# Fetching the row that ends a node's sum in the next partition by one gather, in a two-layer graph network

**Profile.** The page is one execution under the profiler, slowest core; times in us unless marked ns, Lnnn a source line. Parts: engine busy times, 40 slices in busy tenths (PEclk is TensorE's granted clock), DMA queues, the critical chain, the costliest instruction groups (busy, mean ns, idle before and its releaser), DMA issues. The chain is left out here.

```text
span 2101.4 us, 32884 instructions
## 1 busy us (share of the span) xinstructions
PE 1573.9 (75%) x7148; PEld 1134.1 (54%) x7148; DVE 1373.7 (65%) x5103; ACT 952.2 (45%) x2708; POOL 1194.0 (57%) x1543
## 2 busy tenths in 40 slices
PE   0787797697513888882799999996988773788873
PEld 0454454454312777772355555555877772666652
DVE  4445444545379877772999999997750002999995
ACT  0445444545302765561233333333444440677775
POOL 3777777777202777776855554513777774343440
PEclk9856656756655655555799999997999995888886
DMA  2555555555201433331232222213555442778872
GB/s 72 166 178 171 177 179 170 180 176 173 93 2 56 130 114 116 108 111 34 78 102 92 101 93 94 99 69 111 173 163 159 155 135 91 242 256 262 265 254 104
DMA packets 156418, 289.19 MB, mean 138 GB/s; under 512 B 25387, under 2 KB 79015, under 8 KB 156379
## 3 DMA queue, kind: packets, MB, share of 16 engines
q1 hardware_dynamic: 110466, 181.00, 26.6%
q0 software_dynamic: 31424, 56.55, 10.0%
q10 hardware_dynamic: 14488, 51.22, 6.2%
HBM read 168.16 MB, written 128.38 MB: 141 GB/s over the span
## 5 line engine op out<-in xcount | busy, mean ns | idle before, releaser
L523 POOL DMA_INDIRECT gathered<-in_x,idx x392 | 373.1, 952 | 116.3 <-issue 108.3
L1170 PE MATMUL ps_p_m<-bases_sb,gathered_t_m 128*128 128x512 f32 x784 | 362.2, 605 | 5.6 <-DVE odd_m L1240 5.6
L1062 POOL DMA_INDIRECT x_table<-x_s,idx_s x197 | 198.7, 1009 | 70.7 <-issue 70.1
L1446 POOL DMA_INDIRECT delta_table<-delta_s,idx_s x197 | 196.7, 998 | 73.1 <-issue 73.1
L1127 POOL DMA_INDIRECT gathered_m<-x_table,idx_m x196 | 203.3, 1037 | 60.0 <-issue 59.0
L1751 POOL TENSOR_TENSOR rows<-rows,a_all_o 128x1024 f32<-128x1024 f32 x49 | 117.5, 2401 | 208.5 <-DMA rows<-delta_table 184.4
L1170 PEld LDWEIGHTS ps_p_m<-bases_sb,gathered_t_m 128*128 128x128 f32 x784 | 143.2, 193 | 150.6 <-issue 129.6
L631 DVE SCALAR_TENSOR_TENSOR q_sb<-rel_att_all,ew_sb,ps_q 128x128 f32<-128x128 f32 x196 | 55.1, 343 | 249.7 <-PE ps_kv L575 249.4
L774 PE MATMUL ps_f_s<-head_s,ident 128*128 128x128 f32 x784 | 156.2, 362 | 72.5 <-ACT head_s L766 72.2
L1240 DVE SCALAR_TENSOR_TENSOR even_m<-ps_p_m,coef_g_m,even_m 128x128 f32<-128x128 f32 x588 | 200.2, 341 | 13.5 <-ACT odd_m L1207 13.4
L606 ACT ACTIVATE xout<-xin,shift,rstd 128x128 f32<-128x128 f32 (+1 forms) x392 | 156.1, 480 | 112.5 <-DVE shift L641 112.5
(11 more groups left out here) (291 smaller groups left out, 3346.5 us busy)
## 6 DMA issues: line engine op xcount, KB each, us to landing
xd_s<-xd_kept SPq DMA_DIRECT2D x98, 256.0 KB, 4.1
xin<-in_x SPq DMA_DIRECT2D x48, 512.0 KB, 4.8
x_table<-xout ACTq DMA_DIRECT2D x48, 512.0 KB
delta_table<-zeros_m SPq DMA_DIRECT2D x48, 512.0 KB
xg_s<-x_table SPq DMA_DIRECT2D x48, 512.0 KB, 4.3
rows<-x_table SPq DMA_DIRECT2D x48, 512.0 KB, 4.5
rows<-delta_table SPq DMA_DIRECT2D x48, 512.0 KB, 6.2
out<-rows ACTq DMA_DIRECT2D x48, 512.0 KB, 6.2
```

The costliest lines, as they stand in the source:

```text
L523: nc.gpsimd.indirect_dma_start(out=ends[:, s, e, j, :], out_offset=None, in_=m["x"][:, :], in_offset=bass.IndirectOffsetOnAxis(ap=idx[:, s ...
L1062: nc.gpsimd.indirect_dma_start(out=m["x1_table"][:, :], out_offset=bass.IndirectOffsetOnAxis(ap=idx[:, s4, j:j + 1], axis=0), in_=x1[:, s4 ...
L1170: last = mm(ps_p[:, j % 2, half, :, :], s_t, m["bases_sb"][:, half * 512:(half + 1) * 512], start=True, stop=True)
L1446: nc.gpsimd.indirect_dma_start(out=m["delta_table"][:, :], out_offset=bass.IndirectOffsetOnAxis(ap=idx[:, s4, j:j + 1], axis=0), in_=delta ...
```

**Starting point.**

| what | value |
|---|---|
| median of the timed runs | 2101.96 us |
| span of the profiled execution | 2101.4 us |
| TensorE, VectorE, ScalarE, GpSimd busy over the span | 75%, 65%, 45%, 57% |
| sum stage of layer 0, the window 655 to 965 us: TensorE, VectorE, ScalarE, GpSimd busy | 251.50, 223.41, 185.48, 221.59 us |
| the same window: granted TensorE clock, DMA share, GB/s | 0.53, 0.35, 111 |
| sum stage of layer 1, the window 1500 to 1750 us: TensorE, VectorE, ScalarE, GpSimd busy | 192.97, 49.87, 102.75, 184.98 us |
| the same window: granted TensorE clock, DMA share, GB/s | 0.95, 0.45, 143 |
| load of 256 KB by the DMA queue of the sync engine, issue to landing (median) | 4.1 us |

**Reference program.**

```python
# layer 0: attention weights w, values val
h = jax.ops.segment_sum(w[..., None] * val, dst, num_segments=N)
x = _layernorm(x + relu(h))
# layer 1: softmax weights e, relation messages src_r
accum = jax.ops.segment_sum(e[:, None] * src_r, edge_dst, num_segments=n)
ft = accum * norm + w_bias + x @ w_loop
ft = gamma * (ft - ft.mean(0)) / sqrt(ft.var(0) + eps) + beta
x = _layernorm(x + relu(ft))
```

**Modification.**

`pick_heads` on ScalarE and `add_heads` on TensorE go, in both layers. Each finished group of sums is written to a DRAM table by the sync engine's queue (256 KB a group), and before the last group's scatters GpSimd issues one indirect DMA that fetches one row for each partition: the one at which its first node ends, or a row of zeros. VectorE adds it to what `carried_by` gives. Setup computes the 128 row numbers. (Cut to its core.)

```diff
+            nc.gpsimd.iota(step_i[:, :], pattern=[[1, T]], base=1, channel_multiplier=0)
+            nc.gpsimd.iota(part_i[:, :], pattern=[[0, 1]], base=0, channel_multiplier=T + 1)
...
+            cp(part[:, 1:2], part_i[:, :])
+            link(cp(t1[:, 0:T], step_i[:, :]))
+            link(tt(t1[:, 0:T], t1[:, 0:T], head_end[:, :], ALU.mult))
+            link(nc.vector.reduce_sum(part[:, 0:1], t1[:, 0:T], AX.X))
+            link(tt(part[:, 0:1], part[:, 0:1], part[:, 1:2], ALU.add))
+            link(cp(m["head_idx"][:, :], part[:, 0:1]))
...
+def fetch_heads(nc, m, head, landed):
+    nc.gpsimd.indirect_dma_start(
+        out=head[:, :], out_offset=None, in_=m["sums_table"].rearrange("p t d -> (p t) d"),
+        in_offset=bass.IndirectOffsetOnAxis(ap=m["head_idx"][:, 0:1], axis=0),
+    ).then_inc(landed, 16)
...
 # sum_layer0, sync engine
+            def keep(t):
+                sp.wait_ge(s_sum, SUMS * (t.g + 1))
+                sp.dma_start(m["sums_table"][:, ds(1 + G * t.g, G), :], rows[:, ds(1 + G * t.g, G), :])\
+                    .then_inc(s_kept, 16)
...
                 if t:
                     load(t)
+                if pp:
+                    keep(pp)
...
 # sum_layer0, VectorE, TensorE, ScalarE
+            dve.wait_ge(s_head, 16)
-            link(nc.vector.tensor_copy(rows[:, FIX, :], ps_f[:, 0:D]))
+            link(nc.vector.tensor_tensor(rows[:, FIX, :], ps_f[:, 0:D], head[:, :], ALU.add))
...
-                    pe.wait_ge(head_ready[p.slot()], p.uses() + 1)
-                    add_heads(nc, m, ps_f, head[:, p.slot(), :, :]).then_inc(head_used[p.slot()], 1)
...
-                    pick_heads(nc, m, p, head[:, p.slot(), :, :]).then_inc(head_ready[p.slot()], 1)
...
 # sum_layer0, GpSimd
+            def step(t):
+                if t.last:
+                    pool.wait_ge(s_kept, 16 * (NG + 1))
+                    fetch_heads(nc, m, head, s_head)
+                scatter(t, G * t.g, G)
...
 # sum_layer1: the same keep and fetch; ScalarE and the fix turn
-                pick_heads(nc, m, t, head[:, s, :, :]).then_inc(head_ready[s], 1)
+                nc.scalar.activation(m["scrap"][:, 4 + s4:5 + s4], m["eps_col"][:, :], ACT.Copy)
...
+            nc.vector.tensor_tensor(rows[:, FIX, :], ps_f[:, 0:D], head[:, :], ALU.add).then_inc(s_fix, 1)
...
-            nc.vector.tensor_scalar(delta[:, f4, 0, 0:D], ps_f[:, 0:D], valid[:, T:T + 1], None, ALU.mult)\
+            nc.vector.tensor_scalar(delta[:, f4, 0, 0:D], rows[:, FIX, :], valid[:, T:T + 1], None, ALU.mult)\
```

More of the change, by code:

```diff
@@ L131, in program @@
     xd_kept = [nc.dram_tensor(f"xd_kept{n}", [P, T + n, D], F32).ap() for n in range(2)]
+    sums_table = nc.dram_tensor("sums_table", [P, T + 1, D], F32).ap()
     ctx = ExitStack()
@@ L161, in program @@
         scatter_idx = sb("scatter_idx", [P, T + G], I32)
+        head_idx = sb("head_idx", [P, 1], I32)
         ew_sb = sb("ew_sb", [P, T])
@@ L169, in program @@
         eps_col = sb("eps_col", [P, 1])
-        scrap = sb("scrap", [P, 4])
+        scrap = sb("scrap", [P, 8])
         wq_sb = sb("wq_sb", [D, D])
@@ L295, in setup @@
         iota_i = sb("iota_i", [P, RELS], I32)
+        step_i = sb("step_i", [P, T], I32)
+        part_i = sb("part_i", [P, 1], I32)
+        part = sb("part", [P, 2])
         equal = sb("equal", [P, T + 1])
@@ L795, in sum_layer0 @@
         x1 = sb("x1", [P, 4, G, D])
-        head = sb("head", [P, 2, G, D])
+        head = sb("head", [P, D])
         st = sb("st", [P, 2, G, 6])
@@ L813, in sum_layer0 @@
                               "hot_sb", "coef_ps", "coef_done"))
-        head_ready, head_used = sems("head_ready"), sems("head_used")
+        s_kept, s_head = sems("kept", 1)[0], sems("head", 1)[0]
         xd_in, xd_used, sent = sems("xd_in", 4), sems("xd_used", 4), sems("sent", 4)
@@ L835, in save, with step @@
                 sp.dma_start(m["xd_kept"][1][:, ds(col, n), :], x1[:, s4, 0:n, :]).then_inc(saved[s4], 16)
-            def step(t, _, __, ppp):
+            def keep(t):
+                sp.wait_ge(s_sum, SUMS * (t.g + 1))
+                sp.dma_start(m["sums_table"][:, ds(1 + G * t.g, G), :], rows[:, ds(1 + G * t.g, G), :])\
+                    .then_inc(s_kept, 16)
+            def step(t, _, pp, ppp):
                 if t:
                     load(t)
+                if pp:
+                    keep(pp)
                 if ppp:
                     save(ppp, G * ppp.g, G)
+            sp.dma_start(m["sums_table"][:, 0, :], rows[:, 0, :]).then_inc(s_kept, 16)
             in_turns(sp, lambda t: step(*t.back(3)), peeled=2)
@@ L977, in step @@
                         .then_inc(hot_turned[s], 1)
-                if p:
-                    pe.wait_ge(head_ready[p.slot()], p.uses() + 1)
-                    add_heads(nc, m, ps_f, head[:, p.slot(), :, :]).then_inc(head_used[p.slot()], 1)
                 if ppp:
@@ L989, in step @@
                     turn_rows(pp)
-            nc.tensor.matmul(ps_f[:, 0:D], ident[:, :], rows[:, 0, :], start=True, stop=False, skip_group_check=True)
             in_turns(pe, lambda t: step(*t.back(3)), peeled=2)
@@ L995, in _ @@
             pe.wait_ge(s_sum, SUMS * NG)
-            nc.tensor.matmul(ps_f[:, 0:D], m["carried_by"][:, :], rows[:, T, :], start=False, stop=True,
-                             skip_group_check=True).then_inc(s_carried, 1)
+            nc.tensor.matmul(ps_f[:, 0:D], m["carried_by"][:, :], rows[:, T, :], start=True, stop=True)\
+                .then_inc(s_carried, 1)
             step(*turns[1])
@@ L1030, in step @@
                     normalise(pp, G)
-                if p:
-                    act.wait_ge(head_used[p.slot()], p.uses())
-                    act.wait_ge(s_sum, SUMS * (p.g + 1))
-                    pick_heads(nc, m, p, head[:, p.slot(), :, :]).then_inc(head_ready[p.slot()], 1)
                 if ppp:
@@ L1066, in scatter @@
                     ).then_inc(sent[s4], 16)
-            in_turns(pool, lambda t: scatter(t, G * t.g, G))
+            def step(t):
[3 more added lines that the diff above has]
+                scatter(t, G * t.g, G)
+            in_turns(pool, step)
             scatter(FIX_TURN, T, 1)
@@ L1324, in sum_layer1 @@
         ps_g, ps_xd, ps_dd, ps_f = ps("ps_g"), ps("ps_xd"), ps("ps_dd"), ps("ps_f")
-        head_ready, head_used, x_in, grammed = (sems(n) for n in ("head_ready", "head_used", "x_in", "grammed"))
+        x_in, grammed = sems("x_in"), sems("grammed")
+        s_kept, s_head, s_fix = (sems(n, 1)[0] for n in ("kept", "head", "fix"))
         xd_in, summed, masked, sent = sems("xd_in", 4), sems("summed", 4), sems("masked", 4), sems("sent", 4)
@@ L1340, in load, with keep, step @@
                 sp.dma_start(xd[:, s4, :, :], m["xd_kept"][1][:, ds(G * t.g, G), :]).then_inc(xd_in[s4], 16)
-            in_turns(sp, load)
+            def keep(t):
+                sp.wait_ge(s_sum, G * (t.g + 1))
+                sp.dma_start(m["sums_table"][:, ds(1 + G * t.g, G), :], rows[:, ds(1 + G * t.g, G), :])\
+                    .then_inc(s_kept, 16)
+            def step(t, _, pp):
+                if t:
+                    load(t)
+                if pp:
+                    keep(pp)
+            in_turns(sp, lambda t: step(*t.back(2)))
+            for turns in behind_last(2):
+                step(*turns)
             sp.wait_ge(summed[f4], n4)
@@ L1364, in body @@
                 last.then_inc(grammed[s], 1)
-                pe.wait_ge(head_ready[s], u + 1)
-                add_heads(nc, m, ps_f, head[:, s, :, :]).then_inc(head_used[s], 1)
                 products(t)
@@ L1387, in body @@
             def body(t):
-                s, u, s4, u4 = t.slot(), t.uses(), t.slot(4), t.uses(4)
-                act.wait_ge(head_used[s], u)
+                s4, u4 = t.slot(4), t.uses(4)
                 act.wait_ge(sent[s4], 16 * G * u4)
@@ L1424, in _ @@
             dve.wait_ge(s_carried, 1)
+            dve.wait_ge(s_head, 16)
+            nc.vector.tensor_tensor(rows[:, FIX, :], ps_f[:, 0:D], head[:, :], ALU.add).then_inc(s_fix, 1)
             dve.wait_ge(sent[f4], 16 * G * n4)
             dve.wait_ge(summed[f4], n4)
+            dve.wait_ge(s_fix, 1)
             nc.vector.tensor_copy(delta[:, f4, 0, D:D + 1], valid[:, T:T + 1])
-            nc.vector.tensor_scalar(delta[:, f4, 0, 0:D], ps_f[:, 0:D], valid[:, T:T + 1], None, ALU.mult)\
+            nc.vector.tensor_scalar(delta[:, f4, 0, 0:D], rows[:, FIX, :], valid[:, T:T + 1], None, ALU.mult)\
                 .then_inc(masked[f4], 1)
@@ L1450, in scatter, with step @@
                     ).then_inc(sent[s4], 16)
-            in_turns(pool, lambda t: scatter(t, G * t.g, G))
+            def step(t):
+                if t.last:
+                    pool.wait_ge(s_kept, 16 * (NG + 0))
+                    fetch_heads(nc, m, head, s_head)
+                scatter(t, G * t.g, G)
+            in_turns(pool, step)
             scatter(FIX_TURN, T, 1)
```

**Estimate beforehand.** GpSimd, issuing indirect DMAs, was taken to pace both sum stages. Gathers +2.7, fix column +1, writes +1, setup 0 and layer 1's earlier start -1.2 summed to +3.5 us, giving 2105.5 us, within 2100 to 2113 us.

**After the run.** About level: a run takes 0.47% more time than it did.

The changed kernel took 2109.24 us (median of 6 runs, 2104.7 to 2112.08) against 2101.18 us for the kernel before (median of 6, 2094.75 to 2104.53): a ratio of 1.0047, 95% interval 1.0027 to 1.0066. The forecast was 2105.5 us. The profiled execution of the changed kernel has a span of 2103.7 us and is one of its shorter runs, so single stages are compared here, and whole times only over many runs.

A forecast was written before the change was run, and what follows sets the result against it.

The forecast's parts named there:

- GpSimd sets the pace, and the removed work is off the path: Both sum stages: GpSimd paces them, so taking out 156.2 us of head matmuls and the ScalarE copies shortens no group.
- Two gathers, +2.7 us: Sum stages: one added gather on GpSimd in each layer, 1.37 us each, fully on the path, +2.7 us together.
- Layer 1 starts 1.2 us earlier: Layer 1's first group: without the 1.28 us copies ahead of its mask, GpSimd can start about 1.2 us earlier.
- The fix column waits for the gather, +1 us: Layer 0's fix turn: its chain now waits for the gather; 0 to 3 us more show, say 1; layer 1, 0.
- The setup operations, 0: Setup: the added operations fit into the 2.51 us for which VectorE waits for a DMA, costing 0.
- The writes, +1 us: Sum stages: 98 writes of 256 KB compete with scatters' packets; indirect DMAs 0.5% dearer would be 2 us; taken as 1.
- The way to a faster kernel by less work on TensorE and ScalarE: Sum stages: clock and memory traffic ease, indirect DMAs 1009 towards 970 ns, kernel near 2096 us; faster by over 0.2%: 0.12.

**Why the kernel became slower, and what the forecast had right and wrong.**

**Main cause.** The 98 writes of the running sums to DRAM, 256 KB each. Added alone to the kernel before they made it 0.33% slower (2107.08 against 2099.52 us, interval 0.17 to 0.49%); taken out of the changed kernel, with both gathers left in, they took the slowdown of 0.47% with them (2099.12 against 2099.52 us, interval -0.22 to +0.12%). In the profiled executions they cost only in layer 0's sum stage, which grew from 305.5 to 312.8 us from first to last scatter when they alone were added, and went back to 305.3 us when the same 98 writes carried a sixteenth of the bytes.

**How they cost.** Not by making GpSimd wait: with the writes alone its idle time before the scatters stayed at 70 us (70.7 before, 70.2 with them). GpSimd's instructions themselves grew, because they are held when they start in the course of a VectorE operation with two inputs in SBUF, above all the two of 512 columns: a scatter of 0.97 us took 1.41 us when VectorE needed another 0.57 us. The Trainium skill, page "SBUF — State Buffer", section "Who interferes with whom", says that GpSimd and VectorE share a port pair and that the later one blocks until the other's instruction ends. The traces agree for VectorE operations with two inputs in SBUF, with a duration of about 0.85 us plus the rest of VectorE's operation, and at the same rest of some 0.2 us operations with one such input left the scatters at 0.97 to 1.02 us where those with two made 1.03 to 1.11 us. The same section says that a `tensor_tensor` with two inputs in SBUF contends with GpSimd's reads, and yet that a probe saw it not stall a DMA issued by GpSimd. Here it does stall one (the weighing, a tensor_tensor, starts at 801.73 for 0.68 us; the scatter issued at 801.89 took 1.38 us), and the measurement decides for this kind: these scatters are indirect, with their row numbers in SBUF. Whether reading those is what is held, no run here separates.

The way from the writes to the holds is measured too. With the full writes the last row of a group of scatters landed a median 2.1 to 2.5 us after the fourth scatter instead of 1.25 us. ScalarE starts 0.18 us after that landing, so in the median it started a group's rows 0.9 to 1.4 us after the first scatter of GpSimd's group instead of 0.22 us; VectorE follows ScalarE, and its operations met GpSimd's instructions more often or with a longer rest: the time by which these exceeded their undisturbed length rose from 9.9 us to 17.5 us with the writes alone, 7.6 us for a stage that grew by 7.3. With VectorE's wide operations cut into four parts the changed kernel's scatters fell back from 1027 to 1009 ns and the stage from 311.1 to 308.5 us, although the writes and ScalarE's late start stayed. By itself the whole kernel's time did not show that cut (2102.77 us, ratio to the kernel before 0.9998 to 1.0046), so this step rests on the stage of one profiled execution. In the changed kernel layer 0 lost 4.3 us beyond the gather: GpSimd was busy for 2.9 us more and idle for 1.4 us more.

**The total.** With the terms as measured one by one, 2.6 us for the gathers, 1.2 us less at layer 1's start and 7.6 us for the writes, the sum is +9.0 us; the measured difference is +8.1 us (2109.24 less 2101.18). The forecast of +3.5 us was too low by 4.6 us. The outcome lies inside its range of 2100 to 2113 us, but with the largest values that the forecast names for its terms (3 us for the fix column, 2 us for the writes) the sum reaches only 2108.5 us. That the range held is owed to the width left around the sum, and so to luck, not to its mechanism.

**GpSimd sets the pace, and the removed work is off the path.** Right. With only the 784 matmuls and the ScalarE copies taken out, and nothing added, the kernel took 2098.04 against 2099.52 us, 0.04% less with an interval of -0.17 to +0.09%.

**Two gathers, +2.7 us.** Right: 1.29 and 1.30 us on GpSimd. **Layer 1 starts 1.2 us earlier.** Right: from that stage's first GpSimd instruction to its first scatter 5.34 us instead of 6.50.

**The fix column waits for the gather, +1 us.** Too much: GpSimd came for the column 7.0 us after the gather's issue and not 5.5, the row was there after 2.6 us and the column 2.9 us later, 1.45 us ahead of GpSimd, and nothing showed. **The setup operations, 0.** Right: VectorE still waited 1.03 us for the same DMA behind them.

**The writes, +1 us.** This is the term that was mis-sized, by a factor of about seven: added alone, the writes brought 7.6 us by the medians (2107.08 less 2099.52) and 7.3 us in layer 0's stretch. The forecast took them as competition among packets that makes every indirect DMA dearer by a small share. In layer 1, where the DMA share also rose from 0.48 to 0.62 by the writes (in the window 1447 to 1750 us, before against the changed kernel), they cost nothing: 303.3 us from first to last scatter before, 303.4 us with the writes alone. There VectorE runs ahead of GpSimd: in the kernel before, its last running sum ended at 1564 us, 117 us into the 303. In layer 0 VectorE's step hangs on the landing of GpSimd's own scatters, and a shift of one against the other is all the writes needed. The trace of before held the sign: scatters in layer 1 took 1025 ns while VectorE worked beside them (1500 to 1550 us) and 980 ns once it had stopped (1620 to 1700 us).

**The way to a faster kernel by less work on TensorE and ScalarE.** It did not come: after the removal alone the scatters took 1006 ns, against 1009, and the granted clock between 655 and 965 us was 0.50, lower than the 0.53 before. The 2096 us given for it does not follow from 8 us a layer either: 8 us off the forecast make 2097.5 us for one layer.

**A theory that fell on the way.** That the ScalarE copies had kept VectorE out of the scatters' way, so that their removal was the cost. Removing them alone left layer 0's stage at 304.9 us, against 305.5 before, and putting them back into the changed kernel left it at 311.8 us, against 311.1, and the kernel at 2112.28 us.

**What to carry to other kernels.**

When GpSimd's indirect DMAs set the pace, look at what VectorE runs at the moment each of them starts, not only at what GpSimd waits for: a held instruction shows as a longer busy time, while the idle time stays. Extra DMA bytes that no engine waits for can still cost, where the moment at which an engine starts is tied to landings; test them alone, and with the bytes cut and the issues kept. Look at the landing times themselves: the delay of 1 us that started it all stands in the trace. For effects of a few microseconds in two thousand compare the stage between two markers of the pacing engine, since untouched stages vary by more.

**What the hardware showed that was not expected.**

GpSimd instructions of one element per partition were held as well: 0.67 us for an addition that takes some 0.2 us alone, and 4.7 us over 98 of them with the writes alone. A VectorE operation of 0.69 us can thus cost GpSimd more than 0.4 us whatever the size of GpSimd's work.
